# Autocorrelation spectra kept per sequence: row-half transforms, column-half outputs, mask on ScalarE and POOL

## The diff under test

Each spectrum now has one sequence to itself: 32 real and 32 imaginary rows, and beside them the same again, swapped for the context. A transform is a pair of matmuls, on rows 0 to 63 (first sequence) and 64 to 127 (second) of the operands, into two banks. The correlation is one matmul per sequence and channel block with 64 columns moving, in place of two that accumulate with 128. The output is four matmuls with 64 columns of weights each, two per sequence, into partitions 0 to 63 and 64 to 127 of one bank; all stand behind the wait for the odd product. ScalarE copies two banks per context spectrum and one of the odd lag spectra. The mask of the chosen lags moves from VectorE to a Relu on ScalarE (the replaced value is now -2^127, and -2^-126 times that is 2, less 1) and a product on POOL; POOL scales the exponentials by the softmax sum ahead of that. Of the two odd products one is on VectorE, one on POOL. Banks are dealt out anew: the even lag spectra share a pair with the input spectra, and the even and odd context spectra share one.

```diff
-TAKEN = -3.0e38
+TAKEN = -2.0 ** 127
+TAKEN_TO_TWO = -2.0 ** -126
...
 def forward(odd, context):
...
-    out = np.zeros((P, P))
-    for s in range(2):
-        out[s * L:(s + 1) * L, spectrum_rows(s, True)] = re
-        out[s * L:(s + 1) * L, spectrum_rows(s, False)] = im
-    return out
...
+    one = np.concatenate([re, im, im, re] if context else [re, im, re, im], axis=1)
+    return np.concatenate([one, one])
...
+def inverse(odd, sign, scale):
 
     t, r = np.arange(L)[None, :], np.arange(32)[:, None]
     angle = np.pi * (2 * r + odd) * t / L
-    out = np.zeros((P, P))
...
-    return out
...
+    re_re, re_im = 2 * np.cos(angle) / L, sign * 2 * np.sin(angle) / L
+    im_im, im_re = re_re.copy(), -re_im
+    if not odd:
+        re_re[0], im_im[0] = 1 / L, (-1.0) ** t[0] / L
+        re_im[0], im_re[0] = 0.0, 0.0
+    return np.concatenate([re_re, im_im, re_im, im_re]) * scale
...
-        ctx_even, ctx_even_sw = [cut(), cut()], [cut(), cut()]
-        ctx_odd_re, ctx_odd_im = [cut(), cut()], [cut(), cut()]
-        prod_plain, prod_swapped = cut(), cut()
+        ctx_even, ctx_odd = [[cut(), cut()] for _ in range(2)], [[cut(), cut()] for _ in range(2)]
+        corr_prod = [cut(), cut()]
         expz, lagw, lagwT = cut(), cut(), cut()
         out_prod = [cut(), cut()]
-        odd_prod = cut()
-        w_odd_sw = cut()
+        odd_prod = [cut(), cut()]
...
-        ps_x, ps_even, ps_odd, ps_corr, ps_T, ps_w_even, ps_w_odd, ps_out = bank
+        ps_ctx, ps_x, ps_w_odd = (bank[1], bank[2]), (bank[4], bank[7]), (bank[0], bank[5])
+        ps_w_even, ps_out, ps_logits, ps_corr, ps_T = ps_x, bank[0], bank[5], bank[3], bank[6]
...
             def output(p):
-                wait(pe, resid_ready, p)
-                pe.wait_ge(out_products_ready, 2 * p + 1)
-                mm(ps_out[:, :], C["out_even_plain"], out_prod[0], start=True, stop=False)
-                mm(ps_out[:, :], C["out_even_swapped"], out_prod[1], start=False, stop=False)
+                pe.wait_ge(out_products_ready, 2 * p + 2)
                 pe.wait_ge(odd_product_ready, p + 1)
-                mm(ps_out[:, :], C["out_odd"], odd_prod, start=False, stop=True).then_inc(out_psum, 1)
+                for s in range(2):
+                    mm(ps_out[s * L:(s + 1) * L, :], C["out_even"], out_prod[s], start=True, stop=False)
+                for s in range(2):
+                    last = mm(ps_out[s * L:(s + 1) * L, :], C["out_odd"], odd_prod[s], start=False, stop=True)
+                last.then_inc(out_psum, 1)
+
+            def spectra(ps, terms):
+
+                for n, (matrix, moving) in enumerate(terms):
+                    for s in range(2):
+                        rows = slice(s * L, (s + 1) * L)
+                        last = mm(ps[s][:, :], matrix[rows, :], moving[rows, :], start=n == 0, stop=n == len(terms) - 1)
+                return last
+
+            def context_terms(odd):
+                hi, lo = of_halves(matrices_halves, lambda w: w[:, odd * P:(odd + 1) * P])
+                return (hi, ctx_halves[0]), (hi, ctx_halves[1]), (lo, ctx_halves[0])
...
@@ -459,9 +442,9 @@
                     pe.wait_ge(products_ready, p + 1)
                     wait(pe, lags_marked, p)
                     for c in range(KB):
-                        cols = slice(c * P, (c + 1) * P)
-                        mm(ps_corr[:, cols], prod_plain[:, cols], C["corr_plain"], start=True, stop=False)
-                        last = mm(ps_corr[:, cols], prod_swapped[:, cols], C["corr_swapped"], start=False, stop=True)
+                        for s in range(2):
+                            last = mm(ps_corr[:, c * P + s * L:c * P + (s + 1) * L], corr_prod[s][:, c * P:(c + 1) * P], C["corr"],
+                                      start=True, stop=True)
                     last.then_inc(corr_psum, 1)
...
-                        last = mm(ps_w_even[:, 0:E], tile_of(x2T, p)[:, c * P:(c + 1) * P], gate_sb[:, c * E:(c + 1) * E],
+                        last = mm(ps_logits[:, 0:E], tile_of(x2T, p)[:, c * P:(c + 1) * P], gate_sb[:, c * E:(c + 1) * E],
...
                 if live(n, -1):
                     p, _ = pair(h, b, -1)
                     pe.wait_ge(lagwT_ready, p + 1)
-                    mm(ps_w_odd[:, :], C["odd"], lagwT, start=True, stop=True).then_inc(w_odd_psum, 1)
+                    spectra(ps_w_even, ((C["even"], lagwT),)).then_inc(w_even_psum, 1)
                     wait(pe, logits_ready, p - 1)
-                    mm(ps_w_even[:, :], C["even"], lagwT, start=True, stop=True).then_inc(w_even_psum, 1)
+                    wait(pe, resid_ready, p)
+                    spectra(ps_w_odd, ((C["odd"], lagwT),)).then_inc(w_odd_psum, 1)
                 if live(n, 1):
                     p, pb = pair(h, b, 1)
                     pe.wait_ge(ctx_lo_ready, p + 1)
-                    wait(pe, ctx_even_ready, p)
-                    split_product(ps_even[:, :], of_halves(matrices_halves, lambda w: w[:, 0:P]), ctx_halves,
-                                  True, True).then_inc(ctx_even_psum, 1)
+                    wait(pe, ctx_odd_ready, p)
+                    spectra(ps_ctx, context_terms(0)).then_inc(ctx_even_psum, 1)
                     pe.wait_ge(xn_ready, p + 1)
                     wait(pe, products_ready, p)
-                    mm(ps_x[:, :], C["even"], xn, start=True, stop=True).then_inc(x_spectrum, 1)
-                    wait(pe, ctx_odd_ready, p)
-                    split_product(ps_odd[:, :], of_halves(matrices_halves, lambda w: w[:, P:2 * P]), ctx_halves,
...
+                    wait(pe, out_products_ready, 2 * p - 3)
+                    spectra(ps_x, ((C["even"], xn),)).then_inc(x_spectrum, 1)
...
+                if live(n, 1):
+                    p, pb = pair(h, b, 1)
+                    pe.wait_ge(ctx_even_ready, p + 1)
+                    spectra(ps_ctx, context_terms(1)).then_inc(ctx_odd_psum, 1)
...
-                    copy(ctx_even[pb], ps_even[:, :])
-                    copy(ctx_even_sw[pb][0:64, :], ps_even[64:128, :])
-                    copy(ctx_even_sw[pb][64:128, :], ps_even[0:64, :]).then_inc(ctx_even_ready, 1)
+                    copy(ctx_even[pb][0], ps_ctx[0][:, :])
+                    copy(ctx_even[pb][1], ps_ctx[1][:, :]).then_inc(ctx_even_ready, 1)
...
-                    copy(logits[:, bass.ds(p * E, E)], ps_w_even[:, 0:E]).then_inc(logits_ready, 1)
+                    copy(logits[:, bass.ds(p * E, E)], ps_logits[:, 0:E]).then_inc(logits_ready, 1)
...
                 if live(n, -1):
                     p, _ = pair(h, b, -1)
                     act.wait_ge(w_odd_psum, p + 1)
-                    wait(act, odd_product_ready, p)
-                    copy(w_odd_sw[0:64, :], ps_w_odd[64:128, :])
-                    nc.scalar.mul(w_odd_sw[64:128, :], ps_w_odd[0:64, :], -1.0).then_inc(w_odd_sw_ready, 1)
+                    copy(odd_prod[1], ps_w_odd[1][:, :]).then_inc(w_odd_copied, 1)
...
+                if live(n, 0):
+                    p, _ = pair(h, b, 0)
+                    act.wait_ge(lags_marked, p + 1)
+                    nc.scalar.activation(lagw, lagw, ACT.Relu, bias=C["minus_one"], scale=TAKEN_TO_TWO).then_inc(mask_ready, 1)
...
                     p, pb = pair(h, b, 1)
                     act.wait_ge(ctx_odd_psum, p + 1)
+                    wait(act, out_products_ready, 2 * (p - 1))
                     wait(act, odd_product_ready, p - 1)
-                    copy(ctx_odd_re[pb][0:64, :], ps_odd[0:64, :])
-                    copy(ctx_odd_re[pb][64:128, :], ps_odd[0:64, :])
-                    copy(ctx_odd_im[pb][0:64, :], ps_odd[64:128, :])
-                    copy(ctx_odd_im[pb][64:128, :], ps_odd[64:128, :]).then_inc(ctx_odd_ready, 1)
+                    copy(ctx_odd[pb][0], ps_ctx[0][:, :])
+                    copy(ctx_odd[pb][1], ps_ctx[1][:, :]).then_inc(ctx_odd_ready, 1)
...
-                    tt(prod_plain, ps_x[:, :], ctx_even[pb], ALU.mult)
-                    tt(prod_swapped, ps_x[:, :], ctx_even_sw[pb], ALU.mult).then_inc(products_ready, 1)
+                    tt(corr_prod[0], ps_x[0][:, :], ctx_even[pb][0], ALU.mult)
+                    tt(corr_prod[1], ps_x[1][:, :], ctx_even[pb][1], ALU.mult).then_inc(products_ready, 1)
...
                     dve.wait_ge(maxima_ready, p + 1)
+                    wait(dve, lagw_ready, p)
                     largest = tops[:, :, 0:1]
                     tt(segs(top_e[:, :]), tops, largest.to_broadcast([P, SEGS, TOPK]), ALU.subtract)
                     tt(segs(expz), lags, largest.to_broadcast([P, SEGS, L]), ALU.subtract).then_inc(centered, 1)
...
                 if live(n, -1):
                     p, pb = pair(h, b, -1)
                     dve.wait_ge(w_even_psum, p + 1)
-                    tt(out_prod[0], ps_w_even[:, :], ctx_even[pb], ALU.mult)
-                    tt(out_prod[1], ps_w_even[:, :], ctx_even_sw[pb], ALU.mult).then_inc(out_products_ready, 1)
```

(104 more changed lines are left out.)

## What the kernel has to compute

```python
qf = jnp.fft.fft(q, axis=2); kf = jnp.fft.fft(k, axis=2)      # k = v = context
corr = jnp.fft.ifft(qf * jnp.conj(kf), axis=2).real
w, idx = jax.lax.top_k(corr.transpose(0, 1, 3, 2), 8)
w = softmax(w)
for i in range(8):                                            # out[l] += w_i * v[min(idx_i + l, 63)]
    g = jnp.minimum(idx[:, :, None, :, i] + pos, L - 1)
    out = out + w[:, :, None, :, i] * jnp.take_along_axis(v, g, axis=2)
...
x = x + attention(layernorm(x), context, context)
x = x + moe(layernorm(x))
```

## The kernel as it stood

| what | value |
|---|---|
| time, median of three runs (493.04 to 502.26) | 496.55 us |
| the profiled execution: time, span | 497.6 us, 495.8 us |
| busy over the span: TensorE, VectorE, ScalarE, POOL | 443.9, 311.7, 257.9, 275.1 us |
| busy in 90 to 147 us of the span (57 us of the loop): TensorE, VectorE, ScalarE, POOL | 52.66, 52.71, 47.01, 43.25 us |
| granted TensorE clock in 90 to 147 us, as a share of full speed | 1.00 |

### Profiler output for the unedited kernel

The page is one execution under the profiler, slowest core; times in us unless marked ns, Lnnn a source line. Parts: engine busy times, 40 slices in busy tenths (PEclk is TensorE's granted clock), DMA queues, the critical chain, the costliest instruction groups (busy, mean ns, idle before and its releaser), DMA issues.

```text
span 495.8 us, 8720 instructions
## 1 busy us (share of the span) xinstructions
PE 443.9 (90%) x2416; PEld 351.3 (71%) x2416; DVE 311.7 (63%) x960; ACT 257.9 (52%) x520; POOL 275.1 (55%) x327
## 2 busy tenths in 40 slices
PE   3599999989999997999989989998899999999765
PEld 2455666555666554688868969998799999788664
DVE  3789999999999975479546233443344434337647
ACT  3868888878888773443012114554455565612020
POOL 2467677777777663304787201787576740065731
PEclk9989999999999997999989999999999999999969
DMA  8411144555454240082887714788888963366955
GB/s 317 177 44 64 65 149 159 179 179 178 155 179 163 106 171 21 22 297 84 280 254 252 272 35 140 256 299 274 296 270 258 331 209 129 128 186 183 305 160 188
DMA packets 39294, 91.88 MB, mean 185 GB/s; under 512 B 4432, under 2 KB 4432, under 8 KB 39120
## 3 DMA queue, kind: packets, MB, share of 16 engines
q1 hardware_dynamic: 32256, 64.31, 37.8%
q0 software_dynamic: 6992, 27.01, 17.2%
HBM read 49.88 MB, written 41.42 MB: 184 GB/s over the span
## 4 chain that ended last, share of the span: by engine, by line
PE 50%; DVE 15%; issue 9%; POOL 8%; ACT 7%; DMA 7%; another core or an unknown queue 2%; DVEq 0%; POOLq 0%; SPq 0%; ACTq 0%
PE bank L439 39%; DMA y_rows<-sh_act 5%; PE bank L589 4%; DVE top_v L899 3%; POOL arena L1176 3%; POOL arena L1179 3%; PE bank L451 3%; DVE stats L862 2%; DVE resid L887 2%; DVE arena L904 2%; ACT arena L722 2%; ACT arena L721 2%; ACT arena L716 1%; DVE resid L1102 1%
## 5 line engine op out<-in xcount | busy, mean ns | idle before, releaser
L439 PE MATMUL bank<-tokens_hi,shw_hi 128*128 128x512 f32 (+1 forms) x160 | 59.4, 371 | 9.4 <-DVE sh_act L837 7.4
L1265 POOL DMA_INDIRECT arena<-y_rows,pos_i x32 | 32.0, 999 | 49.6 <-DMA y_rows<-sh_act 27.2
L439 PE MATMUL bank<-tokens_lo,shw_hi 128*128 128x512 f32 (+1 forms) x160 | 57.5, 359 | 0.2 <-issue 0.2
L439 PE MATMUL bank<-tokens_hi,shw_lo 128*128 128x512 f32 (+1 forms) x160 | 57.4, 359 | 0.0
L439 PE MATMUL bank<-w_hi,tokens_hi 128*128 x188 | 54.0, 287 | 0.5 <-issue 0.2
L439 PE MATMUL bank<-w_hi,tokens_lo 128*128 x188 | 53.5, 285 | 0.0
L439 PE MATMUL bank<-w_lo,tokens_hi 128*128 x188 | 53.5, 285 | 0.0
L1242 POOL DMA_INDIRECT xs_rows<-x2T,pos_i x32 | 36.5, 1141 | 29.1 <-DVE pos_i L1025 19.7
L439 PE MATMUL bank<-act_lo 128*128 128x512 f32 x96 | 42.1, 548 | 7.8 <-DVE act_lo L946 7.8
L1073 DVE TENSOR_TENSOR act_sb<-bank,silu_sb 128x128 f32<-128x128 f32 x47 | 13.7, 291 | 55.1 <-ACT silu_sb L781 50.9
L1226 POOL CAST w_hi<-x2T 128x1536 fp32r<-128x1536 f32 x13 | 19.0, 1465 | 52.6 <-PE bank L439 51.7
(11 more groups left out here) (149 smaller groups left out, 1263.0 us busy)
## 6 DMA issues: line engine op xcount, KB each, us to landing
y_rows<-sh_act SPq DMA_DIRECT2D x47, 256.0 KB, 3.3
xs_rows<-act_lo SPq DMA_DIRECT2D x10, 1024.0 KB, 5.4
x2T<-w_exp POOLq DMA_DIRECT2D x13, 768.0 KB, 6.3
xg_sb<-xs_rows SPq DMA_DIRECT2D x24, 256.0 KB, 3.7
const_sb<-xs_rows SPq DMA_DIRECT2D x23, 256.0 KB, 4.0
resid<-x SPq DMA_DIRECT2D x16, 256.0 KB, 5.5
arena<-ctx SPq DMA_DIRECT2D x16, 256.0 KB, 5.6
x_rows<-arena SPq DMA_DIRECT2D x16, 256.0 KB, 2.1
```

The lines of the kernel that those rows point to most:

```text
L439: last = mm(ps, a[i], b[k], start=start and n == 0, stop=stop and n == len(terms) - 1)
L1265: nc.gpsimd.indirect_dma_start(y_in[buf], None, y_rows[:, :], bass.IndirectOffsetOnAxis(ap=pos_i[:, col:col + 1], axis=0)).then_inc(y_gath ...
```

## Measured

Run time went up by 0.62%.

The changed kernel takes 497.96 us (median of 27 runs), the kernel before 493.84 us (median of 27, run beside it): the ratio is 1.0062, with a 95% interval of 1.0036 to 1.0088. It is slower by 0.6%, about 3 us.

The account below looks back on a forecast made before the run. The recurring path from residual addition through VectorE, ScalarE, POOL and output matmuls was taken to bound the loop: some 0.7 us more a turn, 11 us over sixteen, 15 with switching and shared banks; 512 us, range 495 to 540.

Parts of the forecast that it names:

- The mask leaves VectorE and 0.5 us is won: Attention loop: without the 1.09 us mask on VectorE, POOL's odd product ends near 99.55, where the old addition ended at 100.06.
- four half-width matmuls need five slots: Output on TensorE: eight passes, halves overlapping and passes starting in order, take 2.15 us, then 0.2 to the residual addition.
- the path's sum, 0.68 us a turn: Recurring path of the attention loop: POOL's product earlier, output longer, addition near 101.95; a turn some 0.7 us longer.
- Each f32 transform needs three slots, 1.3 us more of TensorE, part of it returned by the narrower correlation: TensorE in the loop: three f32 transforms take three slots each instead of two, 1.3 us more, partly returned by the correlation.
- switching in the array and the shared bank pairs: TensorE in the loop: array switching, and transforms waiting for readers of shared bank pairs, raise the loss from 11 to 15 us.
- Sixteen turns: Attention loop: all sixteen turns take the loss of some 0.7 us each, 11 us together.
- The series case: Transforms on TensorE: halves run in series, twelve more passes, 5.2 us a turn, time near 580 us; chance 0.15.
- The faster case, 486 us: Attention loop: halves overlap fully, output costs no more, shorter VectorE work saves 0.6 us a turn; over 2% faster given 0.13.

## Looking back

### Why the prediction was wrong

The prediction was 512 us, 15 us slower; the kernel is slower by 3 us. The direction was right, by the mechanism that the prediction named: the output waits for a product on POOL that now stands behind the scaling. The terms of its sum were mis-sized.

**The main cause of the outcome.** A loop turn went from 11.41 to 11.75 us though every engine had less to do. From the first of the lag maxima to the output matmuls the turn won 0.62 us, as the mask had left VectorE. Between the output matmuls and the next maxima it lost 0.96 us, as all of the output and the correlation now follow POOL. On POOL the scaling, which waits for VectorE's reciprocal, stands ahead of the odd product, and the output waits for that product. With only the odd product made ahead of the scaling a turn took 11.50 us and the kernel 491.72 us (0.9959 of the kernel before, against 1.0062). With the mask back on VectorE and the odd product first again, the new layout took 11.49 us a turn and 493.16 us (1.0006). So POOL's order costs 0.25 of the 0.34 us, and the layout by itself brings no time.

**"The mask leaves VectorE and 0.5 us is won" held.** The prediction had POOL's product end 9.69 us behind the residual addition instead of 10.20; it ended at 9.64. That POOL's scaling would stand ahead of the product and pass the delay on held as well. With the mask alone moved in the old layout, three POOL operations followed the reciprocal and the kernel took 510.68 us, 3.2% more.

**The first step that failed: "four half-width matmuls need five slots"** (a slot is a pass of 0.43 us). They need four. Two of the four passes of the even pair had started by 100.80 us and the other two at 101.23, so that each pass of one half runs beside the same pass of the other; from the start of the output to the residual addition it is 1.98 us. From POOL's end to that addition it is 2.11, where the prediction had 2.40 (five slots and the way to the addition, 99.55 to 101.95). That is 0.29 of the 0.34 us by which the path's sum, 0.68 us a turn, missed the 0.34 measured. The Trainium skill, TensorE: Matmul & The Clock Gate, Part 3, says that matmuls in different row or column groups run concurrently; the trace agrees. With both halves of the transforms on the same rows the four passes of the input transform took 1.81 us to the next start instead of 1.06.

**"Each f32 transform needs three slots, 1.3 us more of TensorE, part of it returned by the narrower correlation" failed for the same reason.** The input transform took 1.06 us to the next start, two slots and 0.2. TensorE's busy time fell from 10.5 to 10.3 us a turn. The narrower correlation returned nothing (1.84 us instead of 1.78).

**The second step that failed: 4 us, 0.25 a turn, for "switching in the array and the shared bank pairs".** No row of the kernel before had shown this term. The wait for a shared bank pair came: TensorE waited 1.23 us a turn for VectorE's second lag product. But POOL's product came later still: TensorE idled another 0.19 us for it, and that hid the first wait. For the switch from half to full width behind the output the trace leaves at most 0.13 us.

**Sixteen turns were counted; twelve steady ones have the loss,** 4.3 us together. The start of the loop gave 0.8 us back. Its end gave 1.1 back, which the prediction did not foresee and which is in part luck as far as can be told: in the two traces compared, a stretch of the kernel before ran at a granted clock of 0.51, which cost it an estimated 2.5 us, and the changed kernel ran at 1.00 there. Whether the change or chance kept the clock up no run shows.

**The series case, "5 us a turn, 580 us", was mis-sized.** With the halves of the transforms on the same rows a turn took 13.96 us, 2.2 more than in the changed kernel: each of five pairs added 0.7 to 0.9 us, and the idle 1.4 us of TensorE in a turn took up part of the sum.

**The faster case, 486 us, had one of its conditions right.** The halves do overlap fully. But the output cost more than before, 2.11 us instead of 1.21 from POOL's end to the addition, as all four of its matmuls stand behind the wait.

Two sums are off by little: 99.55 + 2.15 + 0.2 is 101.90 and not 101.95, and sixteen turns of 0.6 us less give 487 us and not 486.

**Where the engines' saved time went.** Once POOL's order is put right, VectorE's 12% and ScalarE's 21% less busy time per turn lie off the path. The input spectra share two banks with the even lag spectra, so each turn TensorE waits 1.23 us for VectorE's second lag product; then come the input transform, the transposes, a context transform, the output and the correlation, one after another. With the odd product first and the transposes moved into that wait, a turn took 10.93 us and the kernel 488.41 us, ratio 0.9899 (0.9835 to 0.9964). A saving was there, and the order of the instructions on POOL and TensorE kept it from the end.

### What to carry to other kernels

In a software pipeline whose engines are all nearly full (76 to 92% in this loop before the change), write the recurring path as a ring and sum it from one turn's rows; work taken off the fullest engine counts only as far as it lies on that ring. When an operation moves to another engine, look first at what it is put in front of there: here 1.04 us of scaling ahead of a product that had been ready to start cost more than the place of the mask. Two half-size matmuls on different halves of the array can be priced as one, as both the row halves and the column halves showed here; but the row halves were given a bank each, and the bank pair that two spectra then shared brought a wait of 1.23 us a turn with it.

### What the runs showed of the hardware that was not expected

Half-array pairs overlap pass by pass even in f32: the even output pair, four passes of 512 columns, took 0.88 us from its start to the next pair's (101.66 - 100.78), about as long as one full matmul of two passes in the kernel before (0.86 us between two of them, 98.47 - 97.61).

The narrower correlation did not become shorter. Sixteen matmuls of 64 moving columns took 1.84 us from their start to the next transposes' (104.49 - 102.65), sixteen of 128 columns took 1.78 us in the kernel before (102.85 - 101.07). Each has 128 weight columns to load, and the sixteen loads filled 1.86 us; that the loads set the pace is likely, but no run tested it.

The Trainium skill, TensorEngine Tiling (Array Packing), Tiling Modes, says that a change of the tiling mode drains the engine. Where output by column halves is followed by the full-width correlation, 0.99 us passed from one start to the next (102.65 - 101.66), 0.13 beyond two passes; the kernel before, with no such change but behind a wait, took 0.97 there (101.07 - 100.10). A drain, if there is one, costs at most 0.13 us there. Where the input transform by row halves is followed by the full-width transposes it was 1.06 (99.04 - 97.98), 0.20 beyond two passes, also behind a wait.
